# One bias product for four tiles in the second expert layer

**Profiler page.** The page is one execution under the profiler, slowest core; times in us unless marked ns, Lnnn a source line. Parts: engine busy times, 40 slices in busy tenths (PEclk is TensorE's granted clock), DMA queues, the critical chain, the costliest instruction groups (busy, mean ns, idle before and its releaser), DMA issues. The chain is left out here.

```text
span 2176.3 us, 45841 instructions
## 1 busy us (share of the span) xinstructions
PE 1704.6 (78%) x11000; PEld 897.8 (41%) x11000; DVE 1730.8 (80%) x3270; ACT 1591.7 (73%) x3081; POOL 1003.6 (46%) x1965
## 2 busy tenths in 40 slices
PE   5788888873687787887877877877877878788985
PEld 4677777762122222222222222222222222466663
DVE  5345565633899999999999999999999999465640
ACT  2244444432699999999999999999999999433321
POOL 1233333321135556556555555555555555363442
PEclk7799999986699999999999999999999999767865
DMA  3667777674111111111111111111111110135453
GB/s 88 190 174 198 198 197 197 189 202 93 34 29 31 31 28 32 30 28 33 29 29 32 29 30 32 28 31 31 28 32 30 28 32 24 31 116 150 129 147 106
DMA packets 241096, 170.05 MB, mean 78 GB/s; under 512 B 50016, under 2 KB 226248, under 8 KB 241032
## 3 DMA queue, kind: packets, MB, share of 16 engines
q1 hardware_dynamic: 217480, 138.17, 23.0%
q10 hardware_dynamic: 16384, 18.89, 3.7%
q0 software_dynamic: 7168, 12.24, 2.0%
HBM read 117.95 MB, written 51.19 MB: 78 GB/s over the span
## 5 line engine op out<-in xcount | busy, mean ns | idle before, releaser
L1814 DVE TENSOR_REDUCE stat<-ps 128x1 f32<-128x746 f32 x768 | 704.7, 918 | 6.9 <-PE ps L945 6.9
L958 PE MATMUL ps<-parts 99*128 99x373 bf16 (+1 forms) x1536 | 388.1, 334 | 141.6 <-ACT x_t L1258 61.9
L945 PE MATMUL ps<-parts 96*128 96x373 bf16 (+1 forms) x1536 | 390.4, 337 | 136.2 <-ACT rest L1249 59.2
L1258 ACT ACTIVATE x_t<-ps 128x746 f32<-128x746 f32 x384 | 308.2, 803 | 6.3 <-PE ps L958 5.6
L978 PE MATMUL ps<-x_t,v_head 128*17 128x373 f32 (+1 forms) x1536 | 312.4, 485 | 0.0
L945 PEld LDWEIGHTS ps<-parts 96*128 96x128 bf16 (+1 forms) x1536 | 107.5, 110 | 470.3 <-ACT xin L1249 120.3
L958 PEld LDWEIGHTS ps<-parts 99*128 99x128 bf16 (+1 forms) x1536 | 107.3, 109 | 383.6 <-ACT x_t L1258 164.5
L1536 POOL CAST mp<-stat 128x6 bf16<-128x6 f32 x128 | 24.2, 189 | 484.0 <-DVE stat L1814 484.0
L1249 ACT ACTIVATE xin<-ps,stat 128x746 f32<-128x746 f32 x192 | 171.4, 893 | 10.9 <-DVE stat L1814 10.0
L1563 POOL TENSOR_TENSOR stat<-stat,plus_half 128x6 f32<-128x6 f32 x128 | 170.9, 1335 | 14.8 <-POOL mp L1546 6.9
L1820 DVE TENSOR_REDUCE stat<-xin 128x1 f32<-128x746 f32 x192 | 175.3, 913 | 0.0
(11 more groups left out here) (284 smaller groups left out, 3395.7 us busy)
## 6 DMA issues: line engine op xcount, KB each, us to landing
arena<-in_L_ffn_w SPq DMA_DIRECT2D x176, 256.0 KB, 3.7
parts<-parts_dram SPq DMA_DIRECT2D x896, 24.0 KB, 1.7
parts_dram<-parts ACTq DMA_DIRECT2D x256, 72.0 KB, 2.1
ys_dram<-v_all SPq DMA_DIRECT2D x40, 256.0 KB, 2.2
parts<-parts_dram SPq DMA_DIRECT2D x128, 72.0 KB, 1.8
max_dram<-mp_t SPq DMA_DIRECT2D x512, 1.1 KB
v_all<-xs_dram SPq DMA_DIRECT2D x8, 832.0 KB, 6.3
parts<-parts_dram SPq DMA_DIRECT2D x128, 48.0 KB, 1.7
```

Source lines behind the costliest of these rows:

```text
L945: last = nc.tensor.matmul(ps[0:m, 2 * (t % 2) + r, 0:W], q_st[slot][0:SK, c0:c0 + m], k_st[slot][0:SK, r * PITCH:r * PITCH + W], start=Tru ...
L958: last = nc.tensor.matmul(ps[0:m, 4 + r, 0:W], k_st[slot][0:STACK, c0:c0 + m], q_st[slot][0:STACK, r * PITCH:r * PITCH + W], start=True, s ...
L1258: nc.scalar.activation(e_ring[n_slot(slot, t)][:, :, 0:W], ps[:, 4:6, 0:W], ACT.Exp, scale=0.5).then_inc(s["t_exp"], 1)
L1814: nc.vector.tensor_reduce(stat[slot][:, 0, t:t + 1], ps[:, 2 * (t % 2):2 * (t % 2) + 2, 0:W], XY_AXES, ALU.max, negate=True).then_inc(s["n ...
```

**Starting point.**

- time, median of 3 runs: 2187.79 us (2181.93 to 2189.34)
- profiled execution: 2178.13 us
- its span: 2176.3 us
- mean granted TensorE clock: 0.915
- PE busy: 1704.6 us (78%)
- PEld (weight loads) busy: 897.8 us (41%)
- DVE busy: 1730.8 us (80%)
- ACT busy: 1591.7 us (73%)
- POOL busy: 1003.6 us (46%)

**Task.**

```python
B, S, D = x.shape                      # 8, 746, 128
xf = x.reshape(N, D)
probs = jax.nn.softmax(xf @ switch_w.T + switch_b, axis=-1)
route_probs = jnp.max(probs, axis=-1)
routes = jnp.argmax(probs, axis=-1)
...
buf = jnp.zeros((E, capacity, D), dtype=xf.dtype).at[routes, pos].set(xf)
y = jnp.einsum('ecd,efd->ecf', buf, expert_w) + expert_b[:, None, :]
gathered = y[routes, jnp.minimum(pos, capacity - 1)]
out = jnp.where(keep[:, None], gathered, xf) * route_probs[:, None]
```

**Modification.** For a group of four tiles there were four times an fp32 product that opened its quarter of bank 7 and a bf16 bias product of 128 columns that closed it. Now one bf16 bias product of 512 columns, read with a stride from the four experts' packed biases, opens the whole bank, and four fp32 products add to it. The order of adding changes from weights then bias to bias then weights. The semaphore that counts tiles is raised by the fp32 product.

```diff
-                    for j in group1(g):
-                        o = ps[:, 7, (j % 4) * P:(j % 4 + 1) * P]
-                        nc.tensor.matmul(o, xs1_t[(NG1 * b + g) % 2][:, (j % 4) * P:(j % 4 + 1) * P], wb[:, j, 0:C], start=True, stop=False)
-                        nc.tensor.matmul(o, ones_bf[0:PARTS, :], wb[0:PARTS, j, C:BW].bitcast(BF16),
-                                         start=False, stop=True).then_inc(s["up1_ps"], 1)
+                    js = group1(g)
+                    nc.tensor.matmul(ps[:, 7, 0:len(js) * C].rearrange("p (n c) -> p n c", c=C), ones_bf[0:PARTS, :],
+                                     wb[0:PARTS, js[0]:js[-1] + 1, C:BW].bitcast(BF16), start=True, stop=False, skip_group_check=True)
+                    for j in js:
+                        nc.tensor.matmul(ps[:, 7, (j % 4) * P:(j % 4 + 1) * P], xs1_t[(NG1 * b + g) % 2][:, (j % 4) * P:(j % 4 + 1) * P],
+                                         wb[:, j, 0:C], start=False, stop=True, skip_group_check=True).then_inc(s["up1_ps"], 1)
```

**Outcome.** The kernel now needs 1.4% less time.

| | before | after |
|---|---|---|
| median | 2185.17 us (2181.93 to 2189.34, 4 runs) | 2154.30 us (2151.45 to 2161.21, 4 runs) |
| ratio | | 0.986, 95% interval 0.9838 to 0.9882 |
| profiled execution | 2178.13 us | 2161.21 us |
| its span | 2176.3 us | 2159.4 us |
| PE busy, whole span | 1704.6 us | 1661.7 us |

A forecast was written before the change was run, and what follows sets the result against it. The prediction took TensorE's chain of matmuls to bound the third part: 30 groups x 0.7 plus 10 x 1.2 gives 33 us saved, less 5 us for waits, so 2160 us from about 2185, range 2149 to 2174.

The forecast's parts named there:

- TensorE limits the third part before the change: Third part, from the first routed batch's transposes: waits run through TensorE's matmuls almost unbroken; shortening its work shortens the kernel.
- A pair is long because its first weight load has only the short bias product to hide behind: Second expert layer's fp32 pairs: 0.42 us at full clock, 0.72 at half before; back to back 0.30 and 0.46.
- A group falls from 2.2 to 1.4 us, and from 3.5 to 2.25: Four-tile group, full then half clock: one 512-column bias product (0.22, 0.43 us), then four fp32 pairs; 2.3 us without hidden load.
- TensorE saves 33 us: 40 full groups in the third part: 30 at full clock x 0.7 us plus 10 at half clock x 1.2.
- Waits for row loads and evictions cost 5 us of it: Third part: 5 us taken off the saving for eviction waits and row loads that grow as TensorE comes sooner.
- A thinner stream could keep the clock at half and end at 2200 us: Steady iterations: groups gain nothing, other work loses some 3 us a batch, kernel about 2200 us; slower given 0.03.

**Why the prediction was right, with two terms of its sum far off.**

The prediction gave 2160 us (2149 to 2174) and faster with 0.93; measured were 2154.3 us against 2185.2, 31 us less where 28 were forecast. The main cause is that bf16 bias products no longer stand between the fp32 products of the second expert layer. With as many small bias products as before, but ahead of the fp32 products of their group, TensorE was busy for 180.6 us in the third part and the kernel took 2151.8 us; with one large bias product it was 178.8 and 2154.3 us, and with the small ones between the fp32 products 235.4 and 2185.2 us. The saving of TensorE time was twice what the kernel gained: busy time in the third part fell by 57 us, the part by 28 (287.3 to 259.1).

- "TensorE limits the third part before the change": right. Taking work off TensorE made the kernel faster, and taking waits for data away did not: with the row loads issued ahead of the output stores the kernel before stayed at a ratio of 1.0002, and with the last two groups' stores ahead of both at 0.9999, while the second of these orders took the changed kernel from 2154 to 2134 us.
- "A pair is long because its first weight load has only the short bias product to hide behind": right, but half of it. A pair fell from 0.42 to 0.25 us at full clock and from 0.72 to 0.47 at half clock, though the pair itself wasn't touched. In the profile the first fp32 load after a bf16 product starts only where that product's slot ends, and on the other side the bias product's load starts only 0.12 us after the pair's loads have ended, a wait that the prediction didn't name. In a run of fp32 products loads and products run side by side: eight products with their eight loads in 1.00 us. No run separates the two sides.
- "A group falls from 2.2 to 1.4 us, and from 3.5 to 2.25": from 2.2 to 1.31 us and from 3.63 to 2.40 us were measured. The 512-column bias product took 0.31 and 0.53 us where 0.22 and 0.43 were forecast; the difference is about its own weight load, recorded at 0.09 us, which the forecast left out, though no run shows that this is the reason. The pairs were faster than the 0.30 us taken at full clock.
- "TensorE saves 33 us": the step that failed. Busy time in the third part fell by 57 us. The first slip is in the sum: the prediction's own group times, 2.2 or 2.3 less 1.4 us, differ by 0.8 to 0.9, and it multiplied by 0.7. The measured group times give 30 x 0.9 + 10 x 1.2 = 39 us. The other 18 us lie where the prediction has no term. Counting each instruction from its start to the next one's, all groups with their single tiles fell by 49 us (113.5 to 64.8), which is 10 more than 39, and all other instructions of TensorE, the same in number and size, by 8 (121.9 to 114.0). The mean granted clock rose in the same stretch from 0.67 to 0.73, and the prediction took the last two batches at half clock after the change as before. Before, the granted clock stayed at 0.50 from 2095 to 2158 us although PE was busy 53.7 of 62.6 us. After, TensorE had less work and more idle time there (busy 32.8 of 51.6 us from 2087.45 to 2139), and yet the clock rose to full in each of the last two batches, after about two groups. Six of these ten groups then took about 1.3 us instead of 3.6, and transposes between them gained too. Why the clock rose is open. No run separates the clock's part from the rest, so its share of the 18 us is worked out and not measured.
- "Waits for row loads and evictions cost 5 us of it": the second step that failed; 28 us were lost. TensorE's wait for the rows of the next batch went from 2.4 to 18.1 us, for the fused attention output from 2.2 to 9.9, and the idle time before the first product of a group from 9.4 to 12.8. Leaving out the bias altogether took another 17 us of work off TensorE and left the time where it was (2154.1 us). The pace was now that of a loop: scatters of a batch, loads of its rows, the stores of the last two expert groups, which stood behind those loads on SyncE (issued at 2008.0 us in one iteration, though the last group had been copied out at 2002.5), and GpSimd's gathers, which wait for those stores and stand ahead of the next scatters. Issuing these stores first, then the row loads, then the output stores, gave 2133.7 us; the output stores moved alone gave 2149.9 us. Moving the normalisation ahead of the scatters gave nothing (2158.5 us): TensorE's wait for the fusion fell to 2.2 us and that for the rows rose to 32.4.
- "A thinner stream could keep the clock at half and end at 2200 us": it went the other way, 0.67 to 0.73 over the third part.

The two failed terms have opposite signs: 24 us more saved, 23 us more lost. The forecast of 28 us was near the measured 31 by their cancelling, which is luck: with the 57 us that TensorE saved and only 5 us off for waits the sum would have been 2136 us, outside the stated range. The prediction did name the row loads and the evictions, but priced them without following the loop through SyncE's order.

The Trainium skill bears on the loads. In "TensorE: Matmul & The Clock Gate", "Weight-path perf modes", a fast load of weights is granted for 128 columns of a type other than fp32. The trace agrees in direction: a bf16 load took 91 ns, an fp32 load 189 ns before the change; that the fast load makes the difference no run shows. The same page, in Part 3, "What overlaps and what doesn't", lets a load overlap running products only on other rows of the array. The text above that list, "The mechanism", also lets a load into a background weight buffer go ahead. The trace decides against the first sentence, taken alone, for the fp32 run: eight loads and eight products over all 128 rows, each product streaming 128 columns, ended within 1.00 us, while between a bf16 and an fp32 product the wait it describes does show.

**What to carry to other kernels.**

Put products of one type and shape together: a small product of another type between large ones costs more than its own slot. Here, at full clock, the bias product took 0.16 us per tile between the pairs and 0.08 in a row of four, and each fp32 pair took 0.17 us more. When an engine that limits is relieved by 57 us, ask for the next loop through all queues before pricing the gain; one order of issues on SyncE held back some 20 us here, and changing it was worth nothing until TensorE had been relieved. Give a store that others wait for its place ahead of a load that itself waits.

**What the runs showed of the hardware.**

The busy share that the profile gives for TensorE did not tell which of its two levels the granted clock had. Each line below is a stretch and its length in us, then busy time and number of instructions of PE, PEld, DVE, ACT and POOL, the granted clock, the DMA share and GB/s. The kernel before, in steady iterations and in the last two batches:

```profile
1995.00:2000.00 5.00, 5.00 (x32) 3.61 (x30) 4.86 (x21) 1.61 (x4) 2.70 (x3) 1.00 0.39 118
...
2095.42:2158.00 62.58, 53.71 (x200) 36.70 (x199) 12.34 (x52) 14.10 (x27) 17.66 (x18) 0.50 0.48 139
```

The kernel before with the row loads issued ahead of the output stores, in steady iterations:

```profile
2050.00:2090.00 40.00, 38.00 (x145) 26.47 (x146) 17.26 (x70) 8.88 (x16) 13.34 (x14) 0.50 0.37 109
```

The kernel after, around a rise:

```profile
2098.00:2103.00 5.00, 4.22 (x29) 3.33 (x28) 1.99 (x9) 1.19 (x2) 1.15 (x2) 0.50 0.66 195
2103.00:2108.00 5.00, 4.84 (x23) 3.63 (x22) 3.87 (x18) 2.37 (x4) 3.83 (x4) 0.62 0.53 145
2108.00:2113.00 5.00, 4.08 (x31) 3.18 (x29) 1.66 (x6) 1.85 (x4) 4.04 (x4) 1.00 0.61 180
```

PE was busy for 86% of the time in the last two batches before, and for 95% of 40 us in the second kernel, at half clock (1.2 GHz) throughout; in the last stretch after the change it was busy for 82% at full clock (2.4 GHz). In all seven profiles in which the bias came first or was left out, the clock rose to full in each of the last two batches; in the three with bias products between the fp32 products it stayed at half in both. But those same groups ran at full clock in the steady iterations before, as the first line shows, so the place of the bias products is not by itself what decides. What does is open.

Weight loads of fp32 products overlapped one another in a run of such products: at full clock eight loads of some 0.19 us each ended within 0.97 us. A bf16 load between two fp32 pairs stood alone, 0.12 us behind the loads ahead of it and 0.07 us ahead of the next.

Four bias products that each opened their quarter of a bank left most of the bias out of the output; with only the first of them opening, all of it arrived, and the time was about the same (2151.8 and 2154.3 us). The Trainium skill, "PSUM — Partial Sum Buffer", "The four PSUM rules", says why: an opening product clears the marks of the whole bank, so a later add into another quarter overwrites what stood there. The two runs agree with it. The changed kernel, with one product that opens all 512 columns, is on the safe side of that rule.
